# Small weights on another DMA queue, and another order of transposes and logits on TensorE, in a two-layer attention and experts kernel

**Profiler page.** One profiled execution on the slowest core, in us unless ns is written; L12 is line 12 of the kernel. 1 busy time (PEld: TensorE's weight loads), 2 busy tenths in 40 slices (PEclk: granted clock), 3 DMA queues, 4 the chain that ended last, 5 costly groups with the idle time before them and its releaser, 6 DMA issues.

```text
span 669.1 us, 18726 instructions
## 1 busy us (share of the span) xinstructions
PE 504.4 (75%) x5747; PEld 430.7 (64%) x5748; DVE 514.8 (77%) x1134; ACT 481.5 (72%) x1020; POOL 335.9 (50%) x353
## 2 busy tenths in 40 slices
PE   1267999999998999999202474898977999999900
PEld 0255777777777888888101463788876888889800
DVE  4988879899975767677299969889883776767738
ACT  2886888888887767677358875777773776767647
POOL 3600007777733767677400323777770476767720
PEclk9977999999999999999655567999999999999955
DMA  7999000343322434333350370333222244434257
GB/s 258 328 250 242 8 2 25 99 113 111 103 57 46 94 81 91 73 81 74 115 199 1 41 87 18 98 100 94 83 84 47 49 85 82 88 77 88 54 208 296
DMA packets 109950, 69.14 MB, mean 103 GB/s; under 512 B 79194, under 2 KB 93600, under 8 KB 109888
## 3 DMA queue, kind: packets, MB, share of 16 engines
q1 hardware_dynamic: 90048, 47.28, 27.5%
q0 software_dynamic: 19840, 21.07, 13.5%
HBM read 30.93 MB, written 33.18 MB: 96 GB/s over the span
## 4 chain that ended last, share of the span: by engine, by line
PE 49%; DVE 19%; ACT 14%; issue 9%; POOL 4%; DMA 2%; SPq 1%; ACTq 1%; POOLq 0%; DVEq 0%
PE bank L1193 13%; PE bank L1194 13%; PE bank L1195 12%; POOL experts_y L449 4%; PE bank L1310 3%; ACT tv L514 3%; ACT slots L523 3%; PE bank L1375 3%; ACT pt L671 2%; DVE stats L783 2%; PE bank L1361 2%; DVE h L1130 1%; DVE w L1166 1%; DVE x_sb L1173 1%; ACT h L679 1%
## 5 line engine op out<-in xcount | busy, mean ns | idle before, releaser
L449 POOL DMA_INDIRECT experts_y<-prob,ids x156 | 170.8, 1095 | 104.7 <-DVE prob L1136 57.9
L671 ACT ACTIVATE pt<-bank,b 128x256 f32<-128x256 f32 x312 | 122.6, 474 | 61.6 <-PE bank L1195 40.0
L438 POOL DMA_INDIRECT sorted_rows<-xn,pos x128 | 127.3, 995 | 39.4 <-issue 38.4
L1193 PE MATMUL bank<-w,h 128*128 x624 | 121.2, 218 | 6.3 <-DVE h L1130 4.6
L1194 PE MATMUL bank<-w,h 128*128 x624 | 118.6, 218 | 0.1
L1195 PE MATMUL bank<-w,h 128*128 x624 | 118.6, 218 | 0.0
L1193 PE MATMUL bank<-xgt,w 128*128 128x256 f16 x312 | 86.0, 276 | 5.4 <-DVE h L1128 2.9
L1194 PE MATMUL bank<-xgt,w 128*128 128x256 f16 x312 | 85.8, 275 | 0.0
L1195 PE MATMUL bank<-xgt,w 128*128 128x256 f16 x312 | 85.8, 275 | 0.0
L1126 DVE CAST h<-pt 128x512 f16<-128x512 f32 x78 | 35.4, 454 | 50.4 <-ACT pt L671 50.3
L1193 PEld LDWEIGHTS bank<-w,h 128*128 128x128 f16 x624 | 60.3, 97 | 16.5 <-issue 13.3
(11 more groups left out here) (200 smaller groups left out, 1492.1 us busy)
## 6 DMA issues: line engine op xcount, KB each, us to landing
sorted_rows<-slots SPq DMA_DIRECT2D x2, 5031.0 KB, 36.6
w<-experts_y SPq DMA_DIRECT2D x16, 512.0 KB, 7.6
x_sb<-in_L_attn_x SPq DMA_DIRECT2D x8, 512.0 KB, 6.0
h<-in_L_ffn_w SPq DMA_DIRECT2D x16, 256.0 KB
h<-in_L_ffn_W SPq DMA_DIRECT2D x16, 256.0 KB, 3.0
out<-x_sb SPq DMA_DIRECT2D x16, 256.0 KB, 2.9
experts_y<-prob,ids POOLq DMA_INDIRECT x156
w<-in_L_ffn_w POOLq DMA_DIRECT2D x16, 128.0 KB, 27.3
```

The lines of the kernel that those rows point to most:

```text
L438: g.indirect_dma_start(rows_d[l][:, :], bass.IndirectOffsetOnAxis(pos[:, t:t + 1], 0), xn16[:, t, :], None).then_inc(L[l][f"scat{t % 4}"], 16)
L449: g.indirect_dma_start(y_d[l][:, :], bass.IndirectOffsetOnAxis(ids[:, r, t:t + 1], 0), y_sb[:, s % 4, t, :], None, bounds_check=NT * P - 1 ...
L671: a.activation(h32[:, g, c * TS:c * TS + TS], bank[:, 2 + 2 * (r % 2) + g, c * TS:c * TS + TS], ACT.Gelu if l == 0 else ACT.Relu, bias=b1[ ...
L1193: pe.matmul(out, left(0), right(0), start=start, stop=False)
```

**Timings so far.**

| what | value |
|---|---|
| time, median of 3 runs | 671.11 us (670.56 to 673.94) |
| profiled execution, its own time | 670.88 us |
| its span in the trace | 669.1 us |
| busy: PE, DVE, ACT, POOL | 75%, 77%, 72%, 50% |
| busy 345:400, the second norm stage: PE, DVE, ACT | 22.44, 47.25, 48.11 of 55.00 us |

**Reference program.**

```
xn = layernorm(x)
s = softmax((xn Wq^T)(xn Wk^T)^T / sqrt(128)) (xn Wv^T)
e = the larger index of the two largest of xn @ gate_w + gate_b      # 8 experts
g = silu(2 * (gelu(xn @ w1[e] + b1[e]) @ w2[e] + b2[e]))
x = x + s * g
xn = layernorm(x)
s = linear attention over 16 heads of q, k, v = split(xn @ W_qkv^T)
e = argmax(xn @ router_W + router_b), p its softmax probability
g = silu(p * (relu(xn @ W1[e] + b1[e]) @ W2[e] + b2[e]))
x = x + s * g
```

**Modification.** The ten loads of small weights and biases are issued by ScalarE, ahead of its first table load, and no longer by SyncE between the first and the second unit of x; SyncE issues the eight loads of x one after the other. VectorE splits the weights of the later stages (W_qkv) and copies b1 one pair later than the rest, and TensorE's waits are split to match. In both norm stages TensorE's order turns from logits, logits, turn, turn into turn, logits, turn, logits.

```diff
-            sp_.dma_start(runs(x_sb, 0), unit_rows(x_d, 0)).then_inc(s_x[0], 16)
-            for i, w in enumerate((wq_d, wk_d, wv_d)):
-                sp_.dma_start(wsmall[:, i, :], w).then_inc(s_small, 16)
-            sp_.dma_start(wsmall[:, 3:6, :], wqkv_d.rearrange("(g o) d -> o g d", g=3)).then_inc(s_small, 16)
-            for l, (w, b) in enumerate(((gate_w, gate_b), (router_w, router_b))):
-                sp_.dma_start(rw32[:, l, :], w).then_inc(s_small, 16)
-                sp_.dma_start(rbias[:, l, :], b.rearrange("(o e) -> o e", o=1).to_broadcast([P, E])).then_inc(s_small, 16)
-            for l, b in enumerate((eb1, fb1)):
-                sp_.dma_start(b1_rows[l * E * C:(l + 1) * E * C, :], b.rearrange("e (c p) -> (e c) p", p=P)).then_inc(
-                    s_small, 16)
-            for u in range(1, NU):
+            for u in range(NU):
                 sp_.dma_start(runs(x_sb, u), unit_rows(x_d, u)).then_inc(s_x[u], 16)
@@ block.scalar
             a = nc.scalar
+
+            for i, w in enumerate((wq_d, wk_d, wv_d)):
+                a.dma_start(wsmall[:, i, :], w).then_inc(s_small, 16)
...
+            for l, b in enumerate((eb1, fb1)):
+                a.dma_start(b1_rows[l * E * C:(l + 1) * E * C, :], b.rearrange("e (c p) -> (e c) p", p=P)).then_inc(
+                    s_small, 16)
@@ small_weights, VectorE
                 pair(wv16, bank[:, 5, 0:D])
+
+            def small_weights_of_later_stages():
                 dve.wait_ge(s_prep_mm, 3)
                 pair(wqkv16, bank[:, 6, 0:3 * D])
                 dve.wait_ge(s_prep_mm, 4)
@@ body of the norm stage, VectorE
                     if l == 0 and j == 0:
                         small_weights()
+                    if l == 0 and j == 1:
+                        small_weights_of_later_stages()
@@ body of the norm stage, TensorE
                     if l == 0 and j == NJ - 2:
+                        pe.wait_ge(s_prep, 6)
                         t_of(0)
                     if l == 0 and j == NJ - 1:
                         v_of(0)
                     if within(j - 1, NJ):
                         if l == 0 and j == 1:
 
-                            pe.wait_ge(s_prep, 6)
-                        for p in range(2):
-                            logits(2 * j - 2 + p, p)
+                            pe.wait_ge(s_prep, 4)
                     for p in range(2):
                         turn(2 * j + p, p)
+                        if within(j - 1, NJ):
+                            logits(2 * j - 2 + p, p)
```

More of the change, by code:

```diff
@@ L468, in _ @@
             a = nc.scalar
+            for i, w in enumerate((wq_d, wk_d, wv_d)):
+                a.dma_start(wsmall[:, i, :], w).then_inc(s_small, 16)
+            a.dma_start(wsmall[:, 3:6, :], wqkv_d.rearrange("(g o) d -> o g d", g=3)).then_inc(s_small, 16)
+            for l, (w, b) in enumerate(((gate_w, gate_b), (router_w, router_b))):
+                a.dma_start(rw32[:, l, :], w).then_inc(s_small, 16)
+                a.dma_start(rbias[:, l, :], b.rearrange("(o e) -> o e", o=1).to_broadcast([P, E])).then_inc(s_small, 16)
+            for l, b in enumerate((eb1, fb1)):
+                a.dma_start(b1_rows[l * E * C:(l + 1) * E * C, :], b.rearrange("e (c p) -> (e c) p", p=P)).then_inc(
+                    s_small, 16)
             def t_high(b, p):
```

**Forecast.** VectorE and ScalarE were taken to bound both norm stages by turns. A 3.4 us saving at the head and a 4.3 us cost in the second stage summed to +0.9 us, so 672.0 us, range 668.3 to 675.3.

**Effect.** The kernel now needs 1.3% more time.

The changed kernel took 680.93 us (median, 678.32 to 683.82), the kernel before 672.35 us beside it: ratio 1.0129, 95% interval 1.0076 to 1.0183. It is slower by 1.3%. The profiled execution took 678.32 us, its span grew from 669.1 to 676.5 us, by 7.4 us. The engines' busy times are those of before within 1.2 us each, so the 7.4 us are waits.

The account below looks back on a forecast made before the run.

Parts of the forecast that it names:

- the head: Kernel start and first norm stage: earlier x starts units 2 and 3 4.8 us earlier, 3.4 us left after TensorE's new order.
- the second stage: Second norm stage: VectorE reads logits 3.7 us later, then 3.6 us more, some 3.0 us taken back; cost 4.3 us.
- the slow side of the range: Kernel start: small weights may share the engines with x, land near 12 us and take 2 us back, giving 674 us.
- The new order's cost in the first stage: First norm stage: TensorE's new order costs about 1.4 us, weakened because ScalarE bounds it there.
- The strongest case against me: Second norm stage: reordered turns feed ScalarE's last copies earlier, VectorE's delay hidden; about 2.5 us at its end, 664 us total.

**Why the prediction was wrong.**

**The main cause of the slower time** is that VectorE, busy for 47.25 of the 55 us from 345 to 400 us before, reads each unit's logits ahead of its next statistics, and TensorE now computes them behind the 16 transposes of a later unit, which themselves wait for VectorE's low half. VectorE waits 1.46 and 2.00 us in front of one pair of reads of the second norm stage and 1.47 and 1.72 us in front of the next, where it had no wait before. The new order alone made the kernel 0.77% slower (0.49% to 1.06%; 678.5 against 673.4 us), and with VectorE's reading moved behind its other work the whole change measured 0.9994 (0.9961 to 1.0028) of the kernel before, though TensorE's order was the new one. The moved loads, with the later split of W_qkv, cost a smaller part, 0.31% (0.10% to 0.53%) without the new order, because the small weights came at 15.7 us there (15.2 us with the whole change) and not at 7.7 us.

**The step that failed: the head.** The cost of the new order in the second norm stage had been forecast; what failed is the gain that was to offset it. The prediction let x's second unit come 4.0 us earlier and had ScalarE start on units 2 and 3 4.8 us earlier, with 3.4 us of that left at the end of the first norm stage. The first half of the step came near: the statistics of units 0 and 1 ran without a gap, and ScalarE started on these units 3.5 us earlier. But units 2 and 3 started 0.8 us later, and the first exponential came 3.6 us later, a miss of 7.0 us. The span as a whole came out 6.5 us above the forecast: these 7.0 us and 0.9 us of the second stage, less 1.3 us in the stages between. VectorE waited 4.88 us for the small weights, a wait that the sum had put at nothing. I had named this as the slow side of the range, with a landing near 12 us and 2 us lost; it was the case that happened, and larger. With all eight units of x issued in the first 5.1 us, the last small loads (16 KB) took 9.1 us from issue to landing instead of 2.0 us. With six of those units and all that SyncE issues behind them held back, they took 3.0 us from the same queue, and the first exponential came at 57.66 us, 1.9 us ahead of the kernel before where 3.4 us had been forecast. So a gain of the head was there to be had, and it was lost to the traffic beside the small loads.

The Trainium skill (Trainium Kernel Development and Optimization, section Key Constraints) says that the DMAs issued from SyncE, ScalarE and GpSimd run on the same 16 DMA engines and interleave. By that rule another queue is no way around the traffic of x, and the traces agree: 9.1 us with eight units of x issued, 3.0 us with two of them.

**The second stage.** I had VectorE's first reading 3.7 us late (by the prediction's own times it is 374.7 less 370.85, or 3.9 us), the second 3.6 us later again, 3.0 us taken back by the end, 4.3 us in all. The trace has 3.5 us and 3.4 us (VectorE goes on at 377.00 and 394.39 us, against 371.26 and 385.29 us, less the 2.2 us by which the stage began late), and 5.2 us in all. With the order alone the stage lost 4.3 us, as forecast. The other 0.9 us go with TensorE's clock: in front of VectorE's last bias addition the wait was 2.98 us with the whole change, 1.69 us with the order alone and before. The 12 products ahead of the last logits took 2.5 us with the whole change, at a granted clock of 0.50, and 1.3 us with the order alone, at 1.00. Of these 1.3 us of wait some 0.5 us are taken back by two earlier waits that were shorter (2.00 and 1.72 us, 2.12 us each with the order alone).

**The new order's cost in the first stage** was put at 1.4 us. Alone it cost 2.1 us; on top of the late loads only 0.4 us more (63.10 against 62.66 us). Why the two do not add up is not shown. The granted clock is not the same in these runs: it was 1.00 from 44 to 61 us with the order alone, and 0.50 from 46 to 51 us and from 56 to 61 us with the late loads and the old order, where at least 0.8 us of the delay came in a stretch at 0.50.

**The strongest case against me** was that the reordered transposes would feed ScalarE's last copies earlier with VectorE's delay hidden, worth about 2.5 us at the second stage's end. With VectorE's reading moved behind its other work the second stage was 67.8 us long, 0.8 us shorter than before, although its last wait was 1.3 us longer (2.96 against 1.69 us) at a granted clock of 0.50. At the clock of before it would have been some 2.1 us shorter, by my estimate from these two waits. That run moved two things, so the share of the transposes in it is not shown. As changed, the delay was not hidden.

What stays open: the stages between the two norm stages take 271.8 us with the change, 273.2 us before and 274.5 us with the order alone. Their granted clock differs in single stretches; I did not try to hold it fixed.

**What to carry to other kernels.**

Before the producer's order is changed, look at where its consumer reads, and what stands behind that read on the consumer's engine: a read that today needs no wait has a measurable slack. Here, in the second norm stage, it was next to none for unit 1, whose logits TensorE finished at 371.1 us, when VectorE came to read them, and 2.1 us for the next pair (finished at 382.95 us, read at 385.03 us), less than the 3.6 us of the 32 transposes put in front. If transposes must go first, the read has to move too. And small loads that a tight engine needs soon should be in front of the bulk traffic in time; another queue did not do it here (9.1 us from issue to landing), and holding the bulk back did (3.0 us).

**What the runs showed of the hardware.**

A load of 16 KB took 2.0 us from issue to landing behind other small loads and one of 512 KB, and 9.1 us beside eight loads of 512 KB issued from another queue in the first 5.1 us; at 192 KB it was 2.8 and 8.2 us. With only two of these large loads issued, it was 3.0 us at 16 KB and 4.9 us at 192 KB.

The same work of TensorE was granted different clocks in kernels that differ elsewhere. At the end of the second norm stage the whole change, in its windows, ran at 0.50 (1.2 GHz), and the order alone reached 1.00 (2.4 GHz), though TensorE was busy without a gap in both, from 397.83 us with the whole change and from 399.47 us with the order alone. The changed kernel first, then the order alone:

```profile
402.00:404.00 2.00, 2.00 (x54) 1.75 (x53) 0.72 (x4) 1.88 (x1) 0.00 (x0) 0.50 0.03 8
404.00:406.00 2.00, 2.00 (x19) 1.50 (x18) 0.00 (x0) 1.34 (x2) 0.00 (x0) 0.50 0.00 0
```

```profile
404.00:406.00 2.00, 2.00 (x47) 1.87 (x44) 0.45 (x2) 1.98 (x2) 0.00 (x0) 1.00 0.04 8
```

The wait of VectorE behind it is 1.3 us longer at the lower clock. Changed kernel, then the order alone:

```profile
406.57 0.23 DVE L901 TENSOR_TENSOR lg<-bank,rbias 128x64 f32<-128x64 f32 x1 [2.98 <-PE bank L1199]
```

```profile
406.82 0.23 DVE L897 TENSOR_TENSOR lg<-bank,rbias 128x64 f32<-128x64 f32 x1 [1.69 <-PE bank L1195]
```

With the bias addition moved, the profiled execution lost 3.8 us behind the second norm stage (271.6 us to the end, 267.8 us before), with a granted clock of 0.50 from 505 to 510 us and 0.52 from 510 to 515 us, where the kernel before had 1.00. Such differences are as large as those that the parts of this change make, which is why the single parts are read by marks inside a stage and not by one execution's total.
